# Who issues the transfers of the softmax maxima: SyncE instead of ScalarE

## The diff under test

The two `dma_start` calls for each row of maxima move from ScalarE's program to SyncE's. ScalarE no longer waits there for the end of its eviction; SyncE waits for it (semaphore `me`). SyncE's program issues them at fixed places among its weight loads: those of layer 1 behind the second chunk of `g0`, those of layer 7 behind the second, the sixth, the tenth and the twelfth chunk of `l3q`, those of layer 10 behind all loads.

```diff
--- before.py
+++ after.py
@@ -662,6 +662,17 @@
 
         @block.sync
         def _(sp):
+            E = Eng(sp, None)
+
+            def maxima_rows(l, b, ks=range(4)):
+
+                V = views[LAYERS[l]]
+                E.to(l, b)
+                for k in ks:
+                    E.need("me", k + 1)
+                    for j in range(2):
+                        E.sig(sp.dma_start(f32(V.qT[64 * j + 48:64 * j + 49, k, :, :]), f32(mrow[4 * j:4 * j + 4, :])), "mr", 16)
+
             for b in range(BATCH):
                 sp.dma_start(x[:, 2 * b:2 * b + 2, :], dram["x"][b].rearrange("(t p) d -> p t d", p=P)).then_inc(S["x_in"], 16)
                 if b == 0:
@@ -684,6 +695,17 @@
                     for c, ch in enumerate(CHUNKS[who]):
                         n = first[who] + c
                         load(n, ch, n % 2)
+                        if (who, c) == ("g0", 1):
+                            for b in range(BATCH):
+                                maxima_rows(1, b)
+                        if (who, c) == ("l3q", 1):
+                            for b in range(BATCH - 1):
+                                maxima_rows(7, b)
+                            maxima_rows(7, BATCH - 1, (0,))
+                        if who == "l3q" and c in (5, 9, 11):
+                            maxima_rows(7, BATCH - 1, ({5: 1, 9: 2, 11: 3}[c],))
+            for b in range(BATCH):
+                maxima_rows(10, b)
             for b in range(BATCH):
 
                 sp.wait_ge(S["res"], led.at("res", 11, b, 2))
@@ -1044,9 +1066,6 @@
                         E.need("mt", k + 1)
                         E.need("mr", 32 * k)
                         E.sig(act.activation(mrow[0:8, :], PS[0:8, bank, 0:SEQ], ACT.Copy), "me")
-                        E.need("me", k + 1)
-                        for j in range(2):
-                            E.sig(act.dma_start(f32(V.qT[64 * j + 48:64 * j + 49, k, :, :]), f32(mrow[4 * j:4 * j + 4, :])), "mr", 16)
                     elif what == "w":
                         act.wait_ge(S["wdqT"], k + 1)
                         act.activation(w1rows[0][:, :, k, :], PS[:, bank, :].rearrange("p (k n) -> p k n", k=KT), ACT.Copy).then_inc(S["wdqE"], 1)
```

## What the kernel has to compute

```python
def _L3_attn_ref(hidden_states, wq, wk, wv, wo):
    ...
    q = q.reshape(bs, sl, N_HEADS, hd)
    ...
    q = q * cos + _rotate_half(q) * sin
    k = k * cos + _rotate_half(k) * sin
    ...
    scores = jnp.einsum('bhqd,bhkd->bhqk', q, k) / jnp.sqrt(jnp.asarray(hd, q.dtype))
    causal = jnp.tril(jnp.ones((sl, sl), dtype=bool))
    scores = jnp.where(causal[None, None], scores, jnp.finfo(scores.dtype).min)
    attn = jax.nn.softmax(scores, axis=-1)
    out = jnp.einsum('bhqk,bhkd->bhqd', attn, v)
    out = out.transpose(0, 2, 1, 3).reshape(bs, sl, hs)
    return out @ wo
...
    x = x + _L3_attn_ref(_layernorm(x, axis=-1), L3_attn_wq, L3_attn_wk, L3_attn_wv, L3_attn_wo)
```

## Baseline

| what | value |
|---|---|
| time, median of 3 | 2157.8 us |
| the profiled execution: time / span | 2153.86 us / 2152.1 us |
| TensorE matmul busy | 1944.3 us (90%) |
| VectorE busy | 1285.7 us (60%) |
| ScalarE busy | 1035.7 us (48%) |
| chain that ended last: TensorE | 79% |
| chain that ended last: ScalarE / ScalarE's DMA issues (ACTq) | 4% / 1% |
| mean granted TensorE clock | 0.933 of full speed |

### One profiled run, no edit

How to read it: one execution, slowest core, us unless ns; L and a number is a source line. 1 busy time by engine, 2 the same in 40 slices (tenths; PEclk the granted TensorE clock), 3 DMA queues, 4 the chain that set the end, 5 groups by cost and what they waited for, 6 DMA issues and landing times.

```text
span 2152.1 us, 37541 instructions
## 1 busy us (share of the span) xinstructions
PE 1944.3 (90%) x14840; PEld 1545.1 (72%) x14840; DVE 1285.7 (60%) x2554; ACT 1035.7 (48%) x1847; POOL 726.4 (34%) x1038
## 2 busy tenths in 40 slices
PE   3678998799999999999999999878999969899987
PEld 3656665678787888788878887656777747777765
DVE  4676665365566666666666665465656624766753
ACT  2424444353656655665566555533455533244442
POOL 4899991452223222322232215265000225100001
PEclk9977987797999999999999999999999979899998
DMA  3100000110212111211121212011000111000001
GB/s 93 40 6 2 2 2 2 44 37 18 50 50 59 50 59 50 59 50 60 50 59 50 59 49 54 16 49 59 2 2 2 36 33 42 1 3 2 2 2 40
DMA packets 45677, 72.47 MB, mean 34 GB/s; under 512 B 4768, under 2 KB 14112, under 8 KB 45504
## 3 DMA queue, kind: packets, MB, share of 16 engines
q1 hardware_dynamic: 34480, 51.65, 8.1%
q10 hardware_dynamic: 10544, 17.83, 3.1%
q0 software_dynamic: 480, 0.60, 0.1%
HBM read 67.44 MB, written 2.23 MB: 32 GB/s over the span
## 4 chain that ended last, share of the span: by engine, by line
PE 79%; DVE 6%; ACT 4%; issue 4%; POOL 3%; DMA 2%; ACTq 1%; SPq 0%; DVEq 0%; POOLq 0%
PE PS L1652 50%; PE PS L1883 4%; PE PS L2004 4%; PE PS L1771 3%; PE PS L1845 3%; PE PS L1939 2%; PE PS L1827 2%; ACT fa L996 2%; PE PS L1865 2%; PE PS L1668 1%; ACTq L1049 1%; PE PS L2015 1%; PE PS L2018 1%; PE PS L2016 1%; PE PS L1793 1%
## 5 line engine op out<-in xcount | busy, mean ns | idle before, releaser
L1652 PE MATMUL PS<-wC,xT 128*128 128x256 f32 (+2 forms) x1776 | 302.2, 326 | 8.7 <-DVE xT L1430 4.5
L996 ACT ACTIVATE fa<-PS 128x384 f32<-128x384 f32 (+1 forms) x384 | 181.4, 527 | 230.4 <-PE PS L1848 227.4
L1652 PEld LDWEIGHTS PS<-wC,xT 128*128 128x128 f32 x1776 | 258.0, 198 | 34.6 <-issue 10.1
L1334 DVE TENSOR_REDUCE small<-PS 128x3 f32<-128x384 f32 (+1 forms) x384 | 213.3, 598 | 89.0 <-PE PS L1827 85.4
L653 POOL CAST wC<-stage 128x512 fp32r<-128x512 f32 x97 | 63.3, 652 | 411.3 <-PE PS L1652 237.4
L1652 PE MATMUL PS<-wC 128*128 128x512 f32 x768 | 192.5, 408 | 10.1 <-POOL wC L839 10.1
L1652 PEld LDWEIGHTS PS<-wC 128*128 128x128 f32 x768 | 146.4, 192 | 57.7 <-issue 20.8
L839 POOL TENSOR_TENSOR wC<-fa,wC 128x512 fp32r<-128x512 f32 x64 | 85.2, 1352 | 303.8 <-ACT wC L1117 303.7
L1652 PE MATMUL PS<-xT,wC 128*128 128x256 f32 x1152 | 151.0, 291 | 3.0 <-issue 3.0
L1652 PEld LDWEIGHTS PS<-xT,wC 128*128 128x128 f32 x1152 | 143.1, 194 | 10.4 <-issue 10.4
L1652 PE MATMUL PS<-rt,wC 128*128 128x256 f32 x1152 | 149.7, 289 | 0.0
(11 more groups left out here) (269 smaller groups left out, 3849.4 us busy)
## 6 DMA issues: line engine op xcount, KB each, us to landing
fa<-scratch_G ACTq DMA_DIRECT2D x66, 256.0 KB, 4.3
stage<-in_w_l1a_q SPq DMA_DIRECT2D x32, 256.0 KB, 3.2
stage<-in_w_l1a_g SPq DMA_DIRECT2D x32, 256.0 KB, 3.1
stage<-in_w_l1a_o SPq DMA_DIRECT2D x32, 256.0 KB, 2.9
stage<-in_w_l1a_kv SPq DMA_DIRECT2D x17, 256.0 KB, 3.2
stage<-in_w_l2a SPq DMA_DIRECT2D x12, 256.0 KB, 2.8
stage<-in_w_l3a SPq DMA_DIRECT2D x12, 256.0 KB, 2.8
x<-in_x SPq DMA_DIRECT2D x4, 512.0 KB, 10.7
```

Of the source, the lines that this page charges most:

```text
L996: E.sig(act.activation(V.pt[:, 2 * (i % 2) + j, 0:cols], PS[:, j, 0:cols], ACT.Exp, scale=c["scale"]), "pt")
L1334: E.sig(dve.tensor_reduce(nm[:, o_ % 2, 0:n, h:h + 1].rearrange("p t h -> p (t h)"), PS[:, 2 + j, 0:384 if c["causal"] else 512].rearrange ...
L1652: ins = pe.matmul(dst, a, b_, start=(i == 0), stop=(i == len(terms) - 1), skip_group_check=True)
```

## A guess before measuring

The prediction took TensorE to bound the kernel: of 58 us off ScalarE's queue, at most TensorE's 31.2 us of waits could return, about half counted, 16 us, with nothing added on the bounding path, giving 2142 us, range 2124 to 2155.

## Timing with the edit

Run time went down by 1.2%.

The kernel after the change takes 2128.3 us (median of 4, 2126.3 to 2128.81), the kernel before, in the same comparison, 2155.49 us (median of 4): 27.2 us less, a ratio of 0.9877 with a 95% interval of 0.9855 to 0.9899.

What follows compares the result with a forecast made beforehand.

Steps and rivals of the forecast that it cites:

- the mechanism: Three softmax layers: two 580 ns issues per row of maxima, 58 us in all, and the eviction wait leave ScalarE's queue.
- only the time for which TensorE stood idle can come back: Three softmax layers: TensorE is the bound, not ScalarE, so of 58 us only TensorE's idle waits, 31.2 us, are recoverable.
- the ceiling: TensorE's waits that end with ScalarE in the three softmax layers: 17.8 + 5.1 + 5.1 + 3.2 = 31.2 us.
- The exponential's own latency stays: Part of TensorE's 31.2 us of waits is the exponential's latency and remains, so about half, 16 us, is gained.
- Rows that come late cap the gain: Second product reading a row: TensorE, arriving some tenths of a microsecond earlier, may wait for the transfer, limiting those slots' gain.
- The strongest way to a slower kernel: SyncE's slower wake-up and issue land rows 0.8 us late at 48 places: 30 us lost, about 2188 us; slower 0.08.
- SyncE waits for weight splits before two pairs of layer 7, perhaps a microsecond each: Layer 7's last sequence: SyncE waits for weight splits before two pairs, perhaps a microsecond each; called small.

## Afterwards

### Why the prediction came out as it did

The forecast was 2142 us (a range of 2124 to 2155), some 16 us faster; the kernel became 27.2 us faster, 2128.3 us. The direction, the mechanism and the range held; the size was too small, because nearly half of the gain came from a place that the forecast had counted as nothing.

- **The cause, stated outright.** ScalarE spent 1.2 us on issuing two transfers after each of 48 evictions of maxima, and exponentials and other evictions for which TensorE waits stood behind them in its queue. With the transfers left on SyncE and two useless issues of the same size put back on ScalarE, the kernel took 2157.4 us against 2153.75 us before: the whole gain hangs on ScalarE's time, none of it on the transfers being made by another engine. The two useless issues bring back ScalarE's wait for its own eviction too; with that wait and one issue of the two left on ScalarE, three quarters of the gain stayed.
- **The step that was too small: only the time for which TensorE stood idle can come back.** The prediction took 58 us out of ScalarE's queue, named TensorE's waits that end with ScalarE, 31.2 us, as the ceiling, and half of it as the gain. These waits did fall by 12.9 us, to 18.3 us, close to the half that was forecast. But they were not all that could come back, though the whole gain, 27.2 us, stayed below their sum. In the three softmax layers TensorE's idle time fell by 12.7 us and its busy time, for which the forecast had nothing, by another 11.6 us. Busy time holds delay too. In layer 7, with the clock at 0.94 both times, 224 turns of stacks that wait for evictions by ScalarE counted 31.2 us as busy before and 29.7 us after. And 7.3 of the 11.6 us lie in layer 10, where the granted clock was 0.93 before and 0.96 after. How the 11.6 us divide between waits and clock was not measured.
- **The exponential's own latency stays: right as far as is shown.** 18.3 us of these waits remain with none of the 96 issues on ScalarE, and 58 us taken off ScalarE gave 27. Slack swallows a short delay: with one of the two issues left on ScalarE the kernel took 2133.1 us against 2153.75, three quarters of the gain, and the waits in front of the value products were 11.3 us, against 17.8 with two issues and 8.5 with none.
- **Rows that come late cap the gain: it hardly mattered.** TensorE waited four times for a row, 1.5 us in all. The strongest way to a slower kernel, 0.8 us at all 48 places, did not occur: SyncE began to issue 0.02 to 0.03 us after the end of the eviction at 46 of the 48 places, and needs no longer for an issue (573 ns against 580).
- **SyncE waits for weight splits before two pairs of layer 7, perhaps a microsecond each: right.** These two pairs were issued 0.80 us and 0.83 us after the end of their evictions (1693.89 and 1703.69 us, where the evictions ended at 1693.09 and 1702.86).
- **How much of it is the clock.** Executions of the kernel before with a mean granted clock of 0.934 to 0.936 took 2149.1 us in the mean (five of them, 2146.7 to 2152.4); the two after the change at 0.934 and 0.935 took 2128.3 us. So, as an estimate from these few executions, some 21 of the 27 us are there at nearly the same clock. The other 6 us go with a clock that was 0.934 to 0.938 in the four executions after and 0.929 to 0.936 in the 32 executions of the kernel before in the later comparisons. Whether the change keeps the clock up reliably stays open: the fall of the clock in the first sequence of layer 10 was missing in the one trace after the change, but was there with layer 10 alone moved, and also with a single pair moved, which cut the very wait ahead of it from 1.76 to 0.68 us.
- **The layers' gains add up.** With layers 1 and 7 alone moved the kernel was 18.9 us faster than before (by the interval 11.8 to 25.6), with layer 10 alone 8.8 us (3.4 to 12.1), 27.7 us in sum, against 27.2 us for all three: within these intervals no layer's gain was given back in another.

### What to carry to other kernels

An issue of a transfer is work of the engine that issues it: 0.58 us each here, not counted as busy time, and ahead of whatever stands behind it in that queue. Where that engine feeds the bounding one within a microsecond or two, let an idle engine issue, and look at which of its waits come first in its own program. When summing up what such a move can bring, don't take the listed idle time of the bounding engine as a ceiling: its busy time holds waits inside a group of instructions and cycles at the lower clock, here 11.6 of some 24 us.

### What the runs showed of the hardware

- An issue of the same 4 KB transfer costs nearly the same on both engines, 580 ns on ScalarE and 573 ns on SyncE (medians of 96). When both issued at the same instant, ScalarE's median was 603 ns and its longest 1426 ns (1182 ns before), SyncE's median still 573 ns. The Trainium skill (DMA: Bandwidth & Descriptors, "Issuing engines are not separate DMA queues") says that issuing on several engines saves only the sequencer's time for initiating, "which is usually small relative to the DMA itself". The first half agrees: that time, taken off ScalarE, was the whole gain. The second does not hold for these small rows: for the pair that began to issue at 1693.89 us in layer 7, issuing took 1.22 us of the 2.47 us until TensorE's wait for the rows ended at 1696.36 us.
- TensorE's granted clock fell to about half of full speed (1.2 of 2.4 GHz) for some 10 us after a lull in the first sequence of layer 10, in six of the seven traces: before the change TensorE had been busy for 7.18 of the 10.03 us ahead of it, with the one pair moved for 8.13 of 9.90 us. In the trace after the change, where it had been busy for 7.86 of 9.63 us, the clock did not fall; these shares do not tell the cases apart, and the cause stays open. Where it fell, the layer took 236.6 us, where it did not, 231.2 us, with the same 16 pairs on SyncE. The two stretches before the change (stretch, length, busy us of TensorE, its weight loads, VectorE, ScalarE, GpSimd, then the granted clock, the DMA share and GB/s):

```profile
1897.05:1907.08 10.03, 7.18 (x104) 5.50 (x106) 8.43 (x19) 5.05 (x11) 0.00 (x0) 0.96 0.01 2
1907.08:1917.10 10.02, 10.02 (x116) 7.18 (x108) 4.22 (x9) 3.43 (x7) 0.00 (x0) 0.53 0.01 2
```

  and after it:

```profile
1880.67:1890.30 9.63, 7.86 (x118) 6.03 (x118) 8.44 (x19) 5.05 (x11) 0.00 (x0) 1.00 0.01 3
1890.30:1899.93 9.63, 9.38 (x154) 7.14 (x150) 6.89 (x15) 6.19 (x14) 0.00 (x0) 1.00 0.01 3
```
- In the chain that ended last, GpSimd's table lookup for the weights of layer 3, which runs beside layer 1, now makes up a tenth of the span, where before all of GpSimd's work in that chain was 3%. The chain after, by engine and by line:

```profile
PE 73%; POOL 14%; DVE 4%; issue 3%; ACT 2%; DMA 2%; SPq 0%; POOLq 0%; DVEq 0%; ACTq 0%
PE PS L1671 48%; POOL dq L822 6%; PE PS L2023 4%; POOL dq L823 4%; PE PS L1902 3%; PE PS L1790 3%; PE PS L1958 2%; PE PS L1864 2%; PE PS L1846 2%; PE PS L1687 1%; PE PS L2034 1%; PE PS L2037 1%; PE PS L2035 1%; PE PS L1884 1%; ACT fa L1018 1%
```

  ScalarE's issues have left the chain (ACTq 1% before, 0% after). TensorE waits for this lookup once, 3.3 us. The same wait stands in the trace with half of the issues moved (0.8 us) and in the one with layers 1 and 7 moved (0.7 us), and in none of the four traces in which ScalarE issued two transfers at each place in layer 1: a further shortening of layer 1 would meet GpSimd there.
